# Weight-rest products of the shared gate and up: two 64-row matmuls in the two halves of the array, into two banks, for two 128-row matmuls

## The chip, the cores and the metric

The kernel runs on one core of one Trainium2 chip. The metric is the device time of one execution in microseconds (us); the time before is the median of three runs. One further execution was taken by the hardware profiler, and all rows below are from that one.

## The reference, cut to what matters

The program is a small transformer block over 16 sequences of 709 tokens with 192 features: image and text tokens, a layer of gated attention, and a feed-forward layer with eight routed experts and one shared expert. The change lies in the shared expert, which every token passes:

```python
h = h + _L0_ffn_ref(_layernorm(h), ...)

def _L0_ffn_ref(x, router_w, w_gate, w_up, w_down, ws_gate, ws_up, ws_down, sg_w, sg_b):
    ...
    shared = jax.nn.silu(x @ ws_gate) * (x @ ws_up) @ ws_down     # 192 -> 768 -> 192
    alpha = jax.nn.sigmoid(x @ sg_w + sg_b)
    return alpha * shared + (1.0 - alpha) * routed
```

`x` has 192 features per token, `ws_gate` and `ws_up` are 192 x 768 each, `ws_down` is 768 x 192.

## The kernel before, in words

The program is a chain of five stages with a barrier after each: `prepare` (tokens and weights), `attention_tables`, `tokens` (attention and routing), `experts`, and `combine`. The change lies in `combine` alone. There a step handles 256 tokens, and 45 steps (`NCH`) cover all tokens. Rings of three buffers (`RING`) lie between the engines; each engine has its own instruction stream, written out by hand with semaphores, and `pipeline` interleaves the stages of neighbouring steps.

A product in full precision is made from numbers split into a leading part and a rest, both in the type fp32r. The 192 features are 128 (`a`) and 64 (`b`). For the first 128 features the product takes three matmuls: leading weights by leading x (`wah`, `xah`), leading weights by the rest of x (`wah`, `xal`), the weights' rest by leading x (`wal`, `xah`). For the last 64 features x lies twice in one 128-row tile: `xbh` holds the leading part in rows 0 to 63 and the rest in rows 64 to 127. One matmul with the leading weights in both halves (`wbh`) makes two products at once. A last matmul with the weights' rest (`wbl`, in the trace `sgu_b_lo`) completes the group. So each output piece of 128 hidden units by 256 tokens takes five matmuls with 128 rows and 256 moving columns.

Per step there are twelve such pieces: three bank pairs `m` (`ps_g[m]` for gate, `ps_u[m]` for up), each bank with two halves `k`. That is 60 matmuls in `gate_up`, all issued from the helper `mm` (line 38). `down` follows with 24 matmuls (lines 1713 and 1715) for the step before. On ScalarE `x_lead` writes `xah` and `xbh` (lines 1599 and 1600) and `silus` reads `ps_g`; on VectorE `x_rest` writes `xal` and, into rows 64 to 127 of `xbh`, the rest (line 1646), `hiddens` reads `ps_u`, and `sums` adds everything up.

Two other places of the program use matmuls with 64 rows. In `prepare`, `embed` (line 483) alternates between rows 0 to 63 and rows 64 to 127 of the array and between two banks:

```python
last = nc.tensor.matmul(ps_emb[b % 2][:, j % 2, j // 2 * D:(j // 2 + 1) * D],
                        basinT[b % 2][j % 2 * BASIN:(j % 2 + 1) * BASIN, j // 2, :],
                        projT[j % 2 * BASIN:(j % 2 + 1) * BASIN, :], start=True, stop=True)
```

In `tokens`, groups with 128 rows (`Ma` by `x1a`) are followed by 64 rows (`Mb` by `x1b`) in one accumulation, and that by 128 rows again (`rw_a` by `x2a`). These are plain fp32, which the chip runs as two loads and two matmuls each.

Of the kernel before, what the change touches and what calls it, by code (L numbers as in the profile page):

```python
# [4 lines left out]
F32 = mybir.dt.float32  # L5
F32R = mybir.dt.float32r
# [3 lines left out]
ACT = mybir.ActivationFunctionType  # L10
ALU = mybir.AluOpType
AX = mybir.AxisListType

P = 128
B, T, D = 16, 709, 192
DA, DB = 128, D - 128
# [7 lines left out]
NE, HE, HS = 8, 192, 768  # L24
# [10 lines left out]
def mm(nc, out, pairs, start=True, stop=True):  # L35

    for n, (lhsT, rhs) in enumerate(pairs):
        last = nc.tensor.matmul(out, lhsT, rhs, start=start and n == 0, stop=stop and n == len(pairs) - 1)  # L38
    return last


def pipeline(eng, n, ring, stages, peel=1, turn=None):


    for s in range(ring * peel):
        if turn and s % ring == 0:
            turn(s // ring)
        for lag, body in stages:
            if s >= lag:
                body(s - lag, (s - lag) % ring, (s - lag) // ring)  # L50
    with eng.Fori(peel, n // ring) as i:
        if turn:
            turn(i)
        for u in range(ring):
            for lag, body in stages:
                body(ring * i + u - lag, (u - lag) % ring, i + (u - lag) // ring)
    for s in range(n, n + max(lag for lag, _ in stages)):
        if turn and s % ring == 0:
            turn(s // ring)
        for lag, body in stages:  # L60
            if s - lag < n:
                body(s - lag, (s - lag) % ring, (s - lag) // ring)
# [692 lines left out]
def done(c):  # L755

    return c + 1 + RING


def free(c):  # L760

    return c + 1
# [723 lines left out]
def combine(nc, scratch, C, W, out):  # L1486
# [4 lines left out]
    with ctx:  # L1491
        def sb(name, shape, dt=F32):
            return ctx.enter_context(nc.sbuf_tensor(name, shape, dt))

        def ring(name, shape, dt=F32):
            return [sb(f"{name}_{n}", shape, dt) for n in range(RING)]

        def pb(name, shape, dt=F32):
            return ctx.enter_context(nc.psum_tensor(name, shape, dt))

        def sem(name):
            sems.append(nc.alloc_semaphore(name))
            return sems[-1]
# [5 lines left out]
        xb = ring("xb", [P, 2 * P])  # L1509
        h2 = ring("h2c", [P, 2, D])  # L1510
        xah = ring("xah", [P, 2 * P], F32R)
        xal = ring("xal", [P, 2 * P], F32R)
        xbh = ring("xbh", [P, 2 * P], F32R)
        sg = [sb(f"sgs_{n}", [P, 4 * P]) for n in range(MP)]
        pm = [sb(f"pm_{n}", [P, 4 * P]) for n in range(MP)]
        ph = ring("ph", [P, MP, 4 * P], F32R)
# [6 lines left out]
        ps_g = [pb(f"ps_g{n}", [P, 512]) for n in range(MP)]  # L1523
        ps_u = [pb(f"ps_u{n}", [P, 512]) for n in range(MP)]
# [9 lines left out]
        s_xh, s_xl = sem("xc_lead"), sem("xc_rest")  # L1534
# [7 lines left out]
        def done3(c, m):  # L1542


            return MP * c + m + 1 + MP

        @block.sync
        def _(sp):
            def loads(c, b, r):

                sp.wait_ge(s_xl, free(c))
                sp.dma_start(xa[b][:, :], at(scratch["x2T"], c)[0:DA, :]).then_inc(s_x_in[b], 16)
                for q in (0, DB):
                    sp.dma_start(xb[b][q:q + DB, :], at(scratch["x2T"], c)[DA:D, :]).then_inc(s_x_in[b], 16)
                sp.wait_ge(s_o1, free(c))
                sp.dma_start(h2[b][:, :, :].rearrange("p a d -> p (a d)"), at(scratch["h2"], c)).then_inc(s_h2_in[b], 16)

            def store(c, b, r):

                sp.wait_ge(s_o, done(c))  # L1560
                steps = T - c * STEP if isinstance(c, int) and c == NCH - 1 else STEP
                for half in range(2):
                    dst = out.rearrange("(k a) t d -> a t k d", a=2)[half, bass.ds(c * STEP, steps), :, :]
                    sp.dma_start(dst, oo[b][0:steps * HB, half, :]).then_inc(s_o_out[b], 16)
            for b in range(RING):
                sp.sem_inc(s_o_out[b], 32)
            pipeline(sp, NCH, RING, [(0, loads), (5, store)], peel=2)

            for b in range(RING):
                sp.wait_ge(s_o_out[b], 32 * (NCH // RING) + 32)  # L1570
# [17 lines left out]
        @block.scalar  # L1588
        def _(act):

            nc.scalar.activation(th[:, :, :], C["pre"][:, :, :], ACT.Tanh, scale=0.5).then_inc(s_th, 1)
            act.sem_inc(s_xh, RING)
            for s in (s_sg, s_ph):
                act.sem_inc(s, MP)

            def x_lead(c, b, r):
                act.wait_ge(s_x_in[b], 48 * r + 48)
                act.wait_ge(s_g, done3(c - RING, MP - 1) if not isinstance(c, int) or c >= RING else 1)
                nc.scalar.activation(xah[b][:, :], xa[b][:, :], ACT.Copy)
                nc.scalar.activation(xbh[b][:, :], xb[b][:, :], ACT.Copy).then_inc(s_xh, 1)  # L1600

            def silus(c, b, r):

                for m in range(MP + 1):
                    if m < MP:
                        act.wait_ge(s_g, done3(c, m))
                        act.wait_ge(s_pm, done3(c - 1, m))
                        nc.scalar.activation(sg[m][:, :], ps_g[m][:, :], ACT.Silu).then_inc(s_sg, 1)  # L1608
                    if m == 1:

                        act.wait_ge(s_d, free(c))
                    if m > 0:
                        act.wait_ge(s_pm, done3(c, m - 1))
                        nc.scalar.activation(ph[b][:, m - 1, :], pm[m - 1][:, :], ACT.Copy).then_inc(s_ph, 1)  # L1614

            pipeline(act, NCH, RING, [(0, x_lead), (1, silus)])

        @block.vector
        def _(dve):
# [6 lines left out]
            for e in range(1, NE):  # L1626
                last = nc.vector.tensor_scalar(over[:, e, :], flat, float(e * CAP), C["jump"][:, e - 1:e], ALU.is_ge, ALU.mult)  # L1627
# [15 lines left out]
            def x_rest(c, b, r):  # L1643
                dve.wait_ge(s_xh, done(c))
                nc.vector.tensor_tensor(xal[b][:, :], xa[b][:, :], xah[b][:, :].bitcast(F32), ALU.subtract)  # L1645
                nc.vector.tensor_tensor(xbh[b][DB:P, :], xb[b][DB:P, :], xbh[b][DB:P, :].bitcast(F32), ALU.subtract).then_inc(s_xl, 1)  # L1646

            def hiddens(c, b, r):
                for m in range(MP + 1):
# [9 lines left out]
            def sums(c, b, r):  # L1659
# [17 lines left out]
                for k, s_in, s_out in ((0, s_ob, s_o2), (1, s_o2, s_o)):  # L1677
                    dve.wait_ge(s_in, done(c))
                    for half in range(2):
# [3 lines left out]
                            op0=ALU.mult, op1=ALU.add)  # L1683
                    last.then_inc(s_out, 1)
            pipeline(dve, NCH, RING, [(3, sums), (0, x_rest), (1, hiddens)])

        @block.tensor
        def _(pe):
            pe.sem_inc(s_g, MP)
            pe.sem_inc(s_d, RING)  # L1690

            def gate_up(c, b, r):
                pe.wait_ge(s_xl, done(c))
                (wah, wal), (wbh, wbl) = W["sgu_a"], W["sgu_b"]
                for m in range(MP):

                    pe.wait_ge(s_pm, done3(c - 1, m))
                    for bank, w0 in ((ps_g[m], 0), (ps_u[m], HS)):
                        for k in range(2):
                            f = slice(w0 + (2 * m + k) * P, w0 + (2 * m + k + 1) * P)  # L1700
                            last = mm(nc, bank[:, k * 2 * P:(k + 1) * 2 * P],
                                      [(wah[:, f], xah[b][:, :]), (wah[:, f], xal[b][:, :]), (wal[:, f], xah[b][:, :]),
                                       (wbh[:, f], xbh[b][:, :]), (wbl[:, f], xbh[b][:, :])])
                    last.then_inc(s_g, 1)

            def down(c, b, r):
                pe.wait_ge(s_pl, done3(c, MP - 1))
                pe.wait_ge(s_ob, done(c - 1))
                for half in range(2):
                    for m in range(2 * MP):  # L1710
                        t = slice(m % 2 * 2 * P + half * P, m % 2 * 2 * P + (half + 1) * P)

                        nc.tensor.matmul(ps_d[half][:, 0:2 * D], ph[b][:, m // 2, t], W["sdn"][:, 2 * m * D:(2 * m + 2) * D],  # L1713
                                         start=m == 0, stop=False)
                        last = nc.tensor.matmul(ps_d[half][:, 0:D], pl[b][:, m // 2, t], W["sdn"][:, 2 * m * D:(2 * m + 1) * D],  # L1715
                                                start=False, stop=m == 2 * MP - 1)
                last.then_inc(s_d, 1)
            pipeline(pe, NCH, RING, [(1, gate_up), (2, down)])
    nc.clear_and_free_semaphores(sems)
    nc.all_engine_barrier()  # L1720
# [58 lines left out]
```

## Time and profile before

| | |
|---|---|
| median of 3 runs | 1704.66 us (1701.85 to 1716.82) |
| profiled execution, its own time | 1718.9 us |
| its span, first to last instruction | 1717.0 us |
| mean granted TensorE clock over the span | 0.846 |
| PE busy / weight loads busy | 1530.3 us (89%) / 1286.8 us (75%) |
| DVE / ACT / POOL busy | 941.7 / 697.7 / 517.6 us |

PE is TensorE's matmuls, PEld its weight loads, DVE VectorE, ACT ScalarE, POOL GpSimd. A weight load and its matmul are two rows. The ends of matmuls are modelled, so the distance of two starts tells the cost of one in a stream, and its own duration does not. A row with "x8" stands for eight like instructions one after the other; its duration reaches from the first start to the last end. "64\*128" behind the names is rows by columns of the weights.

### The profile page before, as it was taken

Reading aid. Unit: us, or ns where it says so; the run is one execution under the profiler, and the core shown is the slowest. Engines: PE = TensorE matmul, PEld = TensorE weight load, DVE = VectorE, ACT = ScalarE, POOL = GpSimd, SP = SyncE. Lnnn points to the kernel's source line nnn. Section 1 sums busy time; section 2 is a strip of 40 time slices with the busy share of each in tenths; the row PEclk is TensorE's granted clock in tenths of the full one; section 3 lists DMA queues with packets and bytes.
Section 4 is the critical chain, followed back from the end, with each engine's and each line's share of the span. In section 5 each row is a group of like instructions: output and inputs, shape, how many; then the busy total and the mean of one; then the engine's idle time right before and its main releaser. Section 6 shows DMA issues by size and latency. Waiting matters only on the chain. (4 is left out here: it accounts for less than half of the span.)

```text
span 1717.0 us, 35171 instructions
## 1 busy us (share of the span) xinstructions
PE 1530.3 (89%) x8942; PEld 1286.8 (75%) x8943; DVE 941.7 (55%) x3149; ACT 697.7 (41%) x1755; POOL 517.6 (30%) x569
## 2 busy tenths in 40 slices
PE   3758679996999999999099999999699999999997
PEld 3648543493666666666088888888599999999997
DVE  1123311233455545555367777777667777777776
ACT  0122212223555546554055555555444443344432
POOL 2327400000355555555300000000044444444442
PEclk9868755555777868778599999999899999999998
DMA  9999610172444434443123333333323333333332
GB/s 169 169 210 229 133 41 1 43 234 92 130 135 149 149 124 158 132 149 120 65 83 101 100 101 100 101 100 101 101 84 103 101 100 104 104 104 101 100 103 60
DMA packets 212851, 196.88 MB, mean 115 GB/s; under 512 B 28382, under 2 KB 205324, under 8 KB 212812
## 3 DMA queue, kind: packets, MB, share of 16 engines
q1 hardware_dynamic: 170572, 142.36, 31.3%
q0 software_dynamic: 19328, 37.51, 7.7%
q10 hardware_dynamic: 22912, 16.55, 4.2%
q8 instruction: 16, 0.26, 0.1%
q14 instruction: 23, 0.19, 0.0%
HBM read 110.05 MB, written 86.27 MB: 114 GB/s over the span
## 5 line engine op out<-in xcount | busy, mean ns | idle before, releaser
L1584 POOL DMA_INDIRECT yy<-ys,sluc x180 | 195.4, 1085 | 79.6 <-issue 43.0
L923 POOL DMA_INDIRECT xs<-x2r,slu x180 | 176.1, 978 | 57.1 <-issue 56.8
L1608 ACT ACTIVATE sgs<-ps_g 128x512 f32<-128x512 f32 x135 | 80.7, 598 | 260.0 <-PE ps_u L38 260.0
L1580 POOL COPY sluc<-gidx 128x4 uint32 (+1 forms) x45 | 9.5, 211 | 565.4 <-DVE gidx L1632 399.3
L1713 PE MATMUL ps_d<-sdn,ph 128*128 128x384 f32 x540 | 157.5, 359 | 1.8 <-DVE oo L1671 1.8
L453 PE MATMUL ps_img<-tokw,img 96*98 96x192 f32 x512 | 111.7, 387 | 32.6 <-DMA img<-in_x 32.6
L1715 PE MATMUL ps_d<-sdn,pl 128*128 128x192 f32 x540 | 135.6, 251 | 0.0
L453 PEld LDWEIGHTS ps_img<-tokw,img 96*98 96x98 f32 x512 | 103.4, 264 | 41.3 <-DMA img<-in_x 28.0
L1653 DVE TENSOR_TENSOR pm<-sgs,ps_u 128x512 f32<-128x512 f32 x135 | 92.8, 687 | 61.2 <-ACT sgs L1608 59.7
L1054 DVE SCALAR_TENSOR_TENSOR h2s<-ps_o,decay,hx 128x384 f32<-128x384 f32 x45 | 27.8, 618 | 144.0 <-PE ps_o L38 136.2
L1715 PEld LDWEIGHTS ps_d<-sdn,pl 128*128 128x128 f32 x540 | 103.9, 192 | 0.0
L1713 PEld LDWEIGHTS ps_d<-sdn,ph 128*128 128x128 f32 x540 | 102.3, 189 | 2.0 <-issue 2.0
L1656 DVE TENSOR_TENSOR pl<-pm,ph 128x512 fp32r<-128x512 f32 x135 | 93.9, 695 | 4.6 <-ACT ph L1614 0.2
L1412 DVE TENSOR_TENSOR hm<-sg,ps_gu 128x384 f32<-128x384 f32 x94 | 52.0, 554 | 72.3 <-ACT sg L1340 72.3
L1614 ACT ACTIVATE ph<-pm 128x512 fp32r<-128x512 f32 x135 | 85.0, 630 | 12.4 <-DVE pm L1653 11.8
L1340 ACT ACTIVATE sg<-ps_gu 128x384 f32<-128x384 f32 x94 | 46.2, 491 | 105.6 <-PE ps_gu L38 105.6
L909 POOL TENSOR_TENSOR rp<-vp,neghalf 128x4 f32<-128x4 f32 (+1 forms) x45 | 45.4, 1009 | 144.1 <-DVE vp L1072 144.1
L38 PE MATMUL ps_g<-xah,sgu_a_hi 128*128 128x256 f32 x270 | 76.3, 282 | 11.4 <-DVE xbh L1646 11.4
L985 ACT ACTIVATE x1a<-ps_x 128x256 f32<-128x256 f32 x45 | 17.2, 383 | 162.7 <-PE ps_x L1156 162.7
L1155 PE MATMUL ps_x<-ident,x 128*128 128x128 f32 x180 | 66.0, 381 | 14.7 <-ACT x L953 12.7
L1433 PE MATMUL ps_xT<-ident,xt 128*128 128x128 f32 x188 | 51.3, 300 | 30.8 <-DVE turn_e L1395 16.2
L1680 DVE SCALAR_TENSOR_TENSOR oo<-yy,gates,oo 128x192 f32<-128x192 f32 x180 | 67.2, 415 | 15.9 <-DVE oo L1671 8.8
(292 smaller groups left out, 4710.7 us busy)
## 6 DMA issues: line engine op xcount, KB each, us to landing
xt<-xs SPq DMA_DIRECT2D x188, 96.0 KB
ys<-y SPq DMA_DIRECT2D x188, 96.0 KB
img<-in_x SPq DMA_DIRECT2D x48, 196.0 KB
img<-in_x SPq DMA_DIRECT2D x48, 189.0 KB
h<-hbuf SPq DMA_DIRECT2D x45, 192.0 KB, 2.7
kqvo<-kqvo SPq DMA_DIRECT2D x45, 192.0 KB
h<-h2s SPq DMA_DIRECT2D x45, 192.0 KB, 2.9
h2c<-h SPq DMA_DIRECT2D x45, 192.0 KB, 2.4
```

What stands on the lines that cost most here:

```text
L38: last = nc.tensor.matmul(out, lhsT, rhs, start=start and n == 0, stop=stop and n == len(pairs) - 1)
L453: last = nc.tensor.matmul(ps_img[b % 2][0:98, g * D:(g + 1) * D], px, tokw[:, j, :], start=j == 0, stop=j == 7)
L923: nc.gpsimd.indirect_dma_start(scratch["xs"], bass.IndirectOffsetOnAxis(ap=slu[b][:, j:j + 1], axis=0), x2r[b][:, j // 2, :], None).then_i ...
L1155: nc.tensor.transpose(out[:, half * P:(half + 1) * P], x[:, half, 0:DA], ident[:, :])
L1584: nc.gpsimd.indirect_dma_start(yy[b][:, j, :], None, scratch["ys"], bass.IndirectOffsetOnAxis(ap=slu[b][:, j:j + 1], axis=0)).then_inc(s_y ...
L1608: nc.scalar.activation(sg[m][:, :], ps_g[m][:, :], ACT.Silu).then_inc(s_sg, 1)
L1614: nc.scalar.activation(ph[b][:, m - 1, :], pm[m - 1][:, :], ACT.Copy).then_inc(s_ph, 1)
L1653: nc.vector.tensor_tensor(pm[m][:, :], sg[m][:, :], ps_u[m][:, :], ALU.mult).then_inc(s_pm, 1)
L1656: nc.vector.tensor_tensor(pl[b][:, m - 1, :], pm[m - 1][:, :], ph[b][:, m - 1, :].bitcast(F32), ALU.subtract).then_inc(s_pl, 1)
L1680: last = nc.vector.scalar_tensor_tensor(out=oo[b][:, half, :], in0=yy[b][:, 2 * half + k, :], scalar=C["gates"][:, bass.ds(2 * c + half, 1 ...
L1713: nc.tensor.matmul(ps_d[half][:, 0:2 * D], ph[b][:, m // 2, t], W["sdn"][:, 2 * m * D:(2 * m + 2) * D], start=m == 0, stop=False)
L1715: last = nc.tensor.matmul(ps_d[half][:, 0:D], pl[b][:, m // 2, t], W["sdn"][:, 2 * m * D:(2 * m + 1) * D], start=False, stop=m == 2 * MP - 1)
```

## The change

The weights' rest of the last 64 features (`wbl`) needs only the leading part of x, so only 64 rows of that matmul carry a product that counts. After the change this matmul uses 64 rows. The gate's uses rows 0 to 63 of the array, the up's rows 64 to 127. To have the leading part of x in both halves, ScalarE writes it into rows 0 to 63 of `xbh` and into rows 64 to 127 of a new tile `xbd`, with two instructions instead of one, and VectorE subtracts from `xbd`. The loops over gate/up and `k` change places: for each `k`, the four 128-row matmuls of the gate, the four of the up, and then the two 64-row matmuls, the first into `ps_g[m]`, the second into `ps_u[m]`. The number of matmuls stays 60 per step.

```diff
         xbh = ring("xbh", [P, 2 * P], F32R)
+        xbd = ring("xbd", [P, 2 * P], F32R)
...
                 nc.scalar.activation(xah[b][:, :], xa[b][:, :], ACT.Copy)
-                nc.scalar.activation(xbh[b][:, :], xb[b][:, :], ACT.Copy).then_inc(s_xh, 1)
+                nc.scalar.activation(xbh[b][0:DB, :], xb[b][0:DB, :], ACT.Copy)
+                nc.scalar.activation(xbd[b][DB:P, :], xb[b][DB:P, :], ACT.Copy).then_inc(s_xh, 1)
...
-                nc.vector.tensor_tensor(xbh[b][DB:P, :], xb[b][DB:P, :], xbh[b][DB:P, :].bitcast(F32), ALU.subtract).then_inc(s_xl, 1)
+                nc.vector.tensor_tensor(xbh[b][DB:P, :], xb[b][DB:P, :], xbd[b][DB:P, :].bitcast(F32), ALU.subtract).then_inc(s_xl, 1)
...
-                    for bank, w0 in ((ps_g[m], 0), (ps_u[m], HS)):
-                        for k in range(2):
-                            f = slice(w0 + (2 * m + k) * P, w0 + (2 * m + k + 1) * P)
-                            last = mm(nc, bank[:, k * 2 * P:(k + 1) * 2 * P],
-                                      [(wah[:, f], xah[b][:, :]), (wah[:, f], xal[b][:, :]), (wal[:, f], xah[b][:, :]),
-                                       (wbh[:, f], xbh[b][:, :]), (wbl[:, f], xbh[b][:, :])])
+                    for k in range(2):
+                        banks = [(bank[:, k * 2 * P:(k + 1) * 2 * P], slice(w0 + (2 * m + k) * P, w0 + (2 * m + k + 1) * P))
+                                 for bank, w0 in ((ps_g[m], 0), (ps_u[m], HS))]
+                        for out, f in banks:
+                            mm(nc, out, [(wah[:, f], xah[b][:, :]), (wah[:, f], xal[b][:, :]), (wal[:, f], xah[b][:, :]),
+                                         (wbh[:, f], xbh[b][:, :])], stop=False)
+
+                        for (out, f), x, rows in zip(banks, (xbh[b], xbd[b]), (slice(0, DB), slice(DB, P))):
+                            last = nc.tensor.matmul(out, wbl[rows, f], x[rows, :], start=False, stop=True)
                     last.then_inc(s_g, 1)
```

On TensorE, in the first step of `combine`, this stood in the program before, from the gate's second half (`k` = 1) into the up's first half. A row gives the output, the moving and the stationary operand (`sgu_a_hi` is `wah`, `sgu_a_lo` is `wal`, `sgu_b_hi` is `wbh`, `sgu_b_lo` is `wbl`) and the output's size:

```order
L38 MATMUL ps_g<-xah,sgu_a_hi 128x256
L38 MATMUL ps_g<-xal,sgu_a_hi 128x256
L38 MATMUL ps_g<-xah,sgu_a_lo 128x256
L38 MATMUL ps_g<-xbh,sgu_b_hi 128x256
L38 MATMUL ps_g<-xbh,sgu_b_lo 128x256
L38 MATMUL ps_u<-xah,sgu_a_hi 128x256
L38 MATMUL ps_u<-xal,sgu_a_hi 128x256
L38 MATMUL ps_u<-xah,sgu_a_lo 128x256
L38 MATMUL ps_u<-xbh,sgu_b_hi 128x256
L38 MATMUL ps_u<-xbh,sgu_b_lo 128x256
```

On TensorE, at the same place, this stands there after the change, from the second matmul of the step to the first of the next half:

```order
L38 MATMUL ps_g<-xal,sgu_a_hi 128x256
L38 MATMUL ps_g<-xah,sgu_a_lo 128x256
L38 MATMUL ps_g<-xbh,sgu_b_hi 128x256
L38 MATMUL ps_u<-xah,sgu_a_hi 128x256
L38 MATMUL ps_u<-xal,sgu_a_hi 128x256
L38 MATMUL ps_u<-xah,sgu_a_lo 128x256
L38 MATMUL ps_u<-xbh,sgu_b_hi 128x256
L1710 MATMUL ps_g<-xbh,sgu_b_lo 128x256
L1710 MATMUL ps_u<-xbd,sgu_b_lo 128x256
L38 MATMUL ps_g<-xah,sgu_a_hi 128x256
```

The two products with `sgu_b_lo` have moved next to each other, behind the eight others of their `k`; they are the two with 64 rows (the size printed is that of the output, which stays).

On ScalarE, in the third step, this stood there before (numbers are those of the ring buffers and banks):

```order
L1599 ACTIVATE xah_2<-xa_2 128x256
L1600 ACTIVATE xbh_2<-xb_2 128x256
L1608 ACTIVATE sgs_0<-ps_g0 128x512
L1608 ACTIVATE sgs_1<-ps_g1 128x512
L1614 ACTIVATE ph_1<-pm_0 128x512
```

On ScalarE, at the same place, this stands there after the change:

```order
L1602 ACTIVATE xah_2<-xa_2 128x256
L1603 ACTIVATE xbh_2<-xb_2 64x256
L1604 ACTIVATE xbd_2<-xb_2 64x256
L1612 ACTIVATE sgs_0<-ps_g0 128x512
L1612 ACTIVATE sgs_1<-ps_g1 128x512
L1618 ACTIVATE ph_1<-pm_0 128x512
```

One instruction has come in ahead of the silus of the step before; the rest keeps its order.

## Rows read from the trace of the kernel before

**Rows 1.** The page: busy time of PE; the chain that ended last.

```profile
PE 1530.3 (89%) x8942; PEld 1286.8 (75%) x8943; DVE 941.7 (55%) x3149; ACT 697.7 (41%) x1755; POOL 517.6 (30%) x569
...
PE ps_g L38 9%; PE ps_u L38 9%; PE ps_d L1713 6%; PE ps_d L1715 3%; DVE over L1630 0%; DVE over L1627 0%; DVE oo L1664 0%; DVE oo L1671 0%; DVE oo L1680 0%; DVE xbh L1646 0%; DVE xal L1645 0%; DVE gates L1639 0%; DVE gidx L1632 0%; DVEq L1491 0%; DVE gates L1634 0%
```

**Rows 2.** Stretches: length, busy us of each engine (count), granted clock, DMA share, GB/s.

```profile
450.00:650.00 200.00, 200.00 (x893) 135.33 (x893) 107.44 (x765) 105.03 (x281) 107.72 (x109) 0.76 0.43 139
900.00:1200.00 300.00, 288.58 (x1844) 267.38 (x1844) 214.36 (x462) 170.24 (x461) 0.00 (x0) 1.00 0.34 101
1250.00:1700.00 450.00, 450.00 (x3702) 450.00 (x3701) 338.51 (x697) 184.61 (x354) 199.22 (x218) 1.00 0.36 100
```

**Rows 3.** The chain in order of time (start us, us): combine's steps.

```profile
1243.19 2.50 PE ps_g L38 x10
...
1262.42 1.17 PE ps_g L38 x10
1272.64 1.17 PE ps_g L38 x10
...
1298.80 1.14 PE ps_u L38 x10
...
1691.93 1.17 PE ps_g L38 x10
```

**Rows 4.** Tile xbh: duration ns min/median/max, first and last start; last, who waited for it.

```profile
L38 PE MATMUL ps_g<-xbh,sgu_b_lo x270: 276/276/415, 1244.2 to 1697.4; 128*128 128x256 f32 x135
L38 PE MATMUL ps_u<-xbh,sgu_b_lo x270: 276/276/415, 1246.3 to 1698.5; 128*128 128x256 f32 x135
```

**Rows 5.** Timeline (start us, us), tokens: 128 rows, then 64 rows, then 128.

```profile
695.63 0.33 PE L38 MATMUL ps_o<-Ma,x1a 128*128 128x192 f32 x1
695.63 0.19 PEld L38 LDWEIGHTS ps_o<-Ma,x1a 128*128 128x128 f32 x1
...
695.79 0.33 PE L38 MATMUL ps_o<-Ma,x1a 128*128 128x192 f32 x1
696.05 0.43 PE L38 MATMUL ps_o<-Mb,x1b 64*128 64x192 f32 x1
696.05 0.18 PEld L38 LDWEIGHTS ps_o<-Mb,x1b 64*128 64x128 f32 x1 [0.23 <-issue]
...
696.32 0.32 PE L38 MATMUL ps_o<-Mb,x1b 64*128 64x192 f32 x1
696.57 0.28 PE L38 MATMUL ps_lg<-rw_a,x2a 128*128 128x9 f32 x1
696.57 0.19 PEld L38 LDWEIGHTS ps_lg<-rw_a,x2a 128*128 128x128 f32 x1 [0.23 <-issue]
```

**Rows 6.** Timeline, prepare's embed: 128 rows, then lower and upper 64 alternating.

```profile
52.24 0.27 PE L474 MATMUL ps_tT<-ident,basin 128*128 128x128 f32 x1
...
52.44 0.43 PE L483 MATMUL ps_emb<-projT,basinT 64*128 64x192 f32 x2
52.44 0.19 PEld L483 LDWEIGHTS ps_emb<-projT,basinT 64*128 64x128 f32 x2 [0.17 <-issue]
...
52.44 0.92 PE L483 MATMUL ps_emb<-projT,basinT 64*128 64x192 f32 x8
```

**Rows 7.** Timeline, combine: fp32r matmuls and their loads in the stream.

```profile
1395.46 0.28 PE L38 MATMUL ps_g<-xah,sgu_a_lo 128*128 128x256 f32 x1
1395.46 0.19 PEld L38 LDWEIGHTS ps_g<-xbh,sgu_b_hi 128*128 128x128 f32 x1
...
1395.58 0.28 PE L38 MATMUL ps_g<-xbh,sgu_b_hi 128*128 128x256 f32 x1
1395.58 0.19 PEld L38 LDWEIGHTS ps_g<-xbh,sgu_b_lo 128*128 128x128 f32 x1
```

**Rows 8.** Groups of combine: count, busy us, mean ns, idle before, releaser.

```profile
L1608 ACT ACTIVATE sgs<-ps_g 128x512 f32<-128x512 f32 x135 | 80.7, 598 | 260.0 <-PE ps_u L38 260.0
L1600 ACT ACTIVATE xbh<-xb 128x256 fp32r<-128x256 f32 x45 | 18.1, 403 | 0.0
...
L1646 DVE TENSOR_TENSOR xbh<-xb,xbh 64x256 fp32r<-64x256 f32 x45 | 19.0, 422 | 0.6
```

## The prediction

> **What bounds the kernel now.** I read the page first. PE is the busiest engine, and the chain that ended last runs, in its last part, through the gate, up and down matmuls of the last stage and through almost nothing else [rows 1]. Since matmul ends are modelled, 89% busy alone proves nothing. So the next view is the last stage by itself: from 1250 to 1700 us PE and its weight loads are busy 450.00 of 450.00 us at a granted clock of 1.00 (the 2.4 GHz level), VectorE 338.51, ScalarE 184.61 and GpSimd 199.22 us [rows 2]. The chain in order of time tells the same: each step starts with ten matmuls into the gate's bank, and from the start at 1262.42 us to that at 1691.93 us there are 42 steps, so a step takes 429.51 / 42 = 10.23 us [rows 3]. Ten matmuls in the middle of a step take 1.14 us, so one costs 0.114 us [rows 3]; 60 of them are 6.8 us, and the down's 24 the other 3.4. The stage is bound by TensorE, and time that the change adds to or takes from TensorE there is added to or taken from the end one to one, 45 times.
>
> **What a step's matmuls are before.** The rest-of-weights matmuls stand in the stream 270 times for the gate and 270 times for the up, with 128 rows [rows 4]: 6 pairs per step in 45 steps. In the stream a weight load is hidden: the load of the next matmul starts with the current one, and the matmul follows 0.11 to 0.12 us later [rows 7]. A pair costs 2 x 0.114 = 0.23 us.
>
> **What the change adds: two halves that run side by side.** The trace has this form once, in the embedding, in fp32. There two 64-row matmuls, lower rows and upper rows into two banks, both start at 52.44 us, the two ending within 0.43 us, and so do their two loads within 0.19 us [rows 6]. Eight such matmuls take 0.92 us in all: 0.43 for the first two, 0.16 for each further pair. One 128-row fp32 matmul of the same 192 columns in the attention stage also costs 0.16 us (starts at 695.63 and 695.79) [rows 5]. So a pair costs what one full matmul costs, loads included; the second starts under 0.01 us after the first. Carried over to fp32r with 256 columns, a pair takes 0.114 + 0.007 us where two took 0.228: a gain of 0.107 us per pair, and 270 x 0.107 = 28.9 us in all, if nothing else happened.
>
> The Trainium skill states the same in "TensorE: Matmul & The Clock Gate", Part 3 (Packing small matmuls): row tiles run concurrently, and a packed group spans one matmul's duration plus about 4 ns for each further tile. By that rule alone the sum would be a gain of 270 x (0.114 - 0.004) = 29.7 us, an estimate from that page and [rows 3]. Inside a run of 64-row matmuls the embedding's rows agree with it, with under 10 ns from the first to the second.
>
> **What the change adds: a switch from 128 to 64 rows and back.** Here such a run is two matmuls long, so its way in and its way out are taken for every pair. The same trace shows what this costs. In the attention stage two matmuls with 128 rows start at 695.63 and 695.79 us, 0.16 apart. Next come 64 rows in the same accumulation, same engine, no new operand to wait for: the first starts only at 696.05, 0.26 after the last, and its weight load starts at that same 696.05 and not one matmul ahead [rows 5]. The matmul then takes 0.43 us where its neighbours take 0.33, and the second one starts at 696.32, 0.27 later in place of 0.16 [rows 5]. So there are two losses. First, the load waits until the last matmul has nearly left the array: it starts 0.07 us before that matmul's modelled end (695.79 + 0.33 - 696.05). Second, the load itself, some 0.10 us, is no longer hidden. Two starts that would take 0.32 us take 0.53: the switch costs 0.21 us by starts, and 0.10 + 0.10 = 0.20 by the two parts. The way back is the same: from the last 64-row matmul at 696.32 to the load and start of the next 128-row matmul at 696.57 are 0.25 us [rows 5]. The embedding's entry agrees: the last 128-row matmul starts at 52.24 and takes 0.27, the first loads come at 52.44, again 0.07 before its end, and the first two matmuls take 0.43 [rows 6].
>
> For fp32r with 256 columns no row shows a switch, so I carry it over by the part that stays the same in both places, the distance to the modelled end. A matmul there takes 0.276 us [rows 4]. The first load after a switch would start 0.276 - 0.07 = 0.206 us after the last matmul's start, where the next matmul starts at 0.114 in the stream: a loss of 0.09, and the bare load adds 0.10. That is 0.19 per switch; by starts it was 0.21; I take 0.20.
>
> **The sum.** Each pair now has a switch ahead and one behind: the four matmuls of the next `k`, the next bank pair or the down all have 128 rows. Per pair: 2 x 0.20 - 0.107 = 0.29 us more than before. With 270 pairs that is 78.3 us; a step goes from 10.23 to 11.97 us. The bounds: 0.19 per switch gives 0.273 and 74 us, 0.21 gives 0.313 and 85 us. If fp32r does not let the halves run side by side, the 0.107 is lost too: 270 x 0.40 = 108 us. From below, a switch that hides its loads, or costs nothing, is treated under the rivals.
>
> A rule of the Trainium skill bears on the second part of the switch: "TensorE: Matmul & The Clock Gate", Part 2 (step 1, LDWEIGHTS), says that TensorE pulls a weight load ahead of running matmuls where the row groups do not conflict or the load goes into the background buffer. By that rule the bare loads would vanish from the sum. In the stream the rows agree with it [rows 7]; at the switch from 128 to 64 rows they do not, load and matmul start together [rows 5, 6], and I follow the rows.
>
> **The other edits.** ScalarE gets one instruction more per step: two of 64 rows where one of 128 rows took 0.403 us [rows 8]. VectorE's 64-row subtraction of the same 256 elements takes 0.422 us, no less than a full one would, so I count half the rows at the full price: 45 x 0.40 = 18 us more of ScalarE. It lies beside TensorE: ScalarE idles 260.0 us of the stage in wait of the up's matmuls [rows 8], and x is made a step ahead of its use. Were that cover gone, it would cost those 18 us. What stands behind the new instruction on ScalarE is the silu of the step before; who waits for that is VectorE's product and then the down matmuls, which come a whole gate-up later. VectorE's two subtractions keep their cost. With gate and up interleaved by `k`, both banks of a pair still come free and are handed on by one signal after the last matmul, as before. All of this I put at nothing.
>
> The sum against the profiled execution: 1718.9 + 78.3 = 1797.2 us. That execution lies 14 us above the median of the runs, so the forecast for a median is 1704.66 + 78.3 = 1783.0 us, a factor of 1.046.
>
> **The rivals.** First, the other side: the switch costs nothing in fp32r, with the loads drawn ahead and no wait for the array to empty. Then only the gain of side-by-side matmuls is left: 1704.66 - 28.9 = 1675.8 us. The price of a switch decides it: the change is faster only if one switch costs less than 0.107 / 2 = 0.054 us. For it speaks only that no row shows a switch in fp32r; against it, that the change of the row count in the fp32 rows costs nearly four times that. Chance 0.04. Second, the emptying stays but the loads are hidden, which is what the skill's rule on pulled-ahead loads would give: a switch then costs 0.10, a pair 0.20 - 0.107 = 0.093, in all 25 us and 1729.8 us. Against it stands that load and matmul start together in both places [rows 5, 6]. Chance 0.05. Third, the change doesn't do what it says: the halves run one after the other in fp32r, and 108 us come on top: 1812.7 us. For it speaks that only plain fp32 shows the halves side by side; against it, that fp32r uses the same loads of 0.19 us [rows 6, 7]. Chance 0.10. Fourth, the thinner stream lets the granted clock fall to the 1.2 GHz level: ten matmuls took 2.50 us at the start of the stage against 1.14 [rows 3], so a whole stage of 460 us would more than double, to over 2160 us. The attention stage, full of switches, has a mean of 0.76, but the expert stage holds 1.00 with PE idle for 11 of 300 us and weight loads busy 267 [rows 2], and here the stream stays denser than there. Chance 0.02.
>
> **How the numbers follow.** The forecast has the remaining 0.79. Its own bounds are 74 to 85 us on runs from 1701.85 to 1716.82: 1776 to 1802. I reach up to the third rival at 1813 and a little below the first bound, for a switch in fp32r that was priced from fp32: 1770 to 1814. About 1% is what a measurement of this kernel can tell from no change. Faster by over 1% is the first rival, 0.04; within 1% would need a pair that nearly balances, between the first two rivals, 0.02; slower by over 1% has all the rest, 0.94.
>
> **What would show it.** In the changed kernel's trace the lower and upper 64-row matmuls should start within 0.01 us of each other, their loads should start together some 0.21 us after the last 128-row matmul and at the same time as their matmuls, and the next 128-row load 0.21 us plus the bare load after that. The step should be near 11.97 us, VectorE and ScalarE should have the same busy time as before but for 18 us on ScalarE, and the idle time ahead of the silus should grow by about the 78 us. Loads of the 64-row matmuls that start ahead of the last 128-row matmul's end minus 0.07 would prove the sum wrong; so would a step at or under 10.23 us, or a granted clock under 1.00 in the stage.

## The result, and the profile after

The changed kernel takes 1783.91 us (median of 4 runs, 1779.22 to 1794.61) against 1708.53 us of the kernel before in the same comparison (4 runs, 1701.85 to 1716.82). The ratio is 1.0444 with a 95% interval of 1.0387 to 1.0501: slower, as forecast. In this document a median is over all executions of a kernel, while a ratio leaves out the few that ran in a slower state.

The page of the changed kernel, with the same parts as in [rows 1]: busy times, and the chain that ended last.

```profile
PE 1603.6 (90%) x8942; PEld 1291.9 (73%) x8943; DVE 941.4 (53%) x3149; ACT 718.5 (40%) x1800; POOL 500.9 (28%) x569
...
PE ps_g L38 10%; PE ps_u L38 7%; PE ps_d L1720 6%; PE ps_g L1710 5%; PE ps_d L1722 3%; DVE over L1634 0%; DVE over L1631 0%; DVE oo L1668 0%; DVE oo L1675 0%; DVE oo L1684 0%; PE ps_u L1710 0%; DVE xbh L1650 0%; DVE xal L1649 0%; DVE gates L1643 0%; DVE gidx L1636 0%
```

TensorE's matmuls are 73 us longer busy and their count is the same, 8942. The weight loads are busy for as long as before (1286.8 us, [rows 1]) in a longer span: they have gaps now. Line 1710 is that of the two 64-row matmuls. The stretch of the last stage that answers to the third line of [rows 2]:

```profile
1250.00:1750.00 500.00, 500.00 (x3504) 436.07 (x3503) 322.65 (x670) 191.38 (x373) 173.67 (x209) 1.00 0.31 87
```

TensorE is still what the stage waits for, at a granted clock of 1.00. But its weight loads, busy for 450.00 of 450.00 us before, leave 64 of 500 us empty. The chain in order of time (start us, us, what), to be laid beside [rows 3], first at the stage's start and then two steps near its end:

```profile
1228.00 1.22 PE ps_g L38 x4
...
1742.67 0.49 PE ps_g L38 x4
1743.16 0.47 PE ps_u L38 x4
1743.63 0.31 PE ps_g L1710
1743.94 0.67 PE ps_g L38 x4
1744.62 0.45 PE ps_u L38 x4
1745.07 0.31 PE ps_g L1710
1745.38 0.65 PE ps_g L38 x4
1746.04 0.45 PE ps_u L38 x4
1746.49 0.31 PE ps_g L1710
1746.80 0.65 PE ps_g L38 x4
...
1754.66 0.49 PE ps_g L38 x4
```

A step is 1754.66 - 1742.67 = 11.99 us; before it was 10.23. One `k` of one bank pair, from 1745.38 to 1746.80, takes 1.42 us for its ten matmuls where it took 1.14 [rows 3]. Four 128-row matmuls in the stream take 0.45 us. The first four after a pair take 0.65, and the two of the pair take 0.31 together.

The stage began at 1228.00 us of a span of 1779.9 us, so it took 551.9 us; before it began at 1243.19 of 1717.0 us and took 473.8 [rows 3]. The difference is 78.1 us. The stages ahead were 15.2 us shorter in this execution, with no change in them. This first part differs from one execution to the next: in the profiles told of below, whose kernels all share it, the last stage starts between 1243 and 1251 us. So the experiments are compared by the step as well, which does not contain it.

One pair in the timeline (start us, us), fp32r, the form that no row of before showed:

```profile
1401.13 0.28 PE L38 MATMUL ps_u<-xah,sgu_a_lo 128*128 128x256 f32 x1
1401.14 0.19 PEld L38 LDWEIGHTS ps_u<-xbh,sgu_b_hi 128*128 128x128 f32 x1
...
1401.25 0.28 PE L38 MATMUL ps_u<-xbh,sgu_b_hi 128*128 128x256 f32 x1
...
1401.45 0.18 PEld L1710 LDWEIGHTS ps_g<-xbh,sgu_b_lo 64*128 64x128 f32 x1
1401.45 0.38 PE L1710 MATMUL ps_g<-xbh,sgu_b_lo 64*128 64x256 f32 x1
1401.46 0.18 PEld L1710 LDWEIGHTS ps_u<-xbd,sgu_b_lo 64*128 64x128 f32 x1
1401.46 0.38 PE L1710 MATMUL ps_u<-xbd,sgu_b_lo 64*128 64x256 f32 x1
1401.77 0.19 PEld L38 LDWEIGHTS ps_g<-xah,sgu_a_hi 128*128 128x128 f32 x1
1401.77 0.38 PE L38 MATMUL ps_g<-xah,sgu_a_hi 128*128 128x256 f32 x1
...
1401.99 0.28 PE L38 MATMUL ps_g<-xal,sgu_a_hi 128*128 128x256 f32 x1
```

In the stream a load runs a whole matmul ahead (1401.14 for the matmul at 1401.25). At the change to 64 rows it does not: load and matmul both start at 1401.45, 0.20 us after the last matmul. The matmul takes 0.38 us in place of 0.28, as it waits for its load. The upper half follows within 0.01 us. The way back has the same shape: load and matmul at 1401.77, 0.31 after the pair's start (0.20 plus the pair's own bare load), 0.38 us long.

The groups on ScalarE in the last stage (count, busy us, mean ns, idle before, releaser), for [rows 8]:

```profile
L1612 ACT ACTIVATE sgs<-ps_g 128x512 f32<-128x512 f32 x135 | 81.0, 600 | 318.5 <-PE ps_u L1710 289.6 <-DVE pm L1657 28.9
L1604 ACT ACTIVATE xbd<-xb 64x256 fp32r<-64x256 f32 x45 | 18.6, 414 | 0.5
...
L1603 ACT ACTIVATE xbh<-xb 64x256 fp32r<-64x256 f32 x45 | 18.1, 402 | 0.0
```

The two halves cost 402 and 414 ns where the whole took 403: half the rows cost the full price, 18.6 us more in all.

### The profile page after: what moved, and what is told of

It reads as the page before. It is cut to its first block and busy times, and to the rows that moved or that the text cites. A ratio compares the mean times of both kernels' runs of the same rounds, so it can differ in the third digit from the quotient of the medians.

```text
span 1779.9 us, 35216 instructions
## 1 busy us (share of the span) xinstructions
PE 1603.6 (90%) x8942; PEld 1291.9 (73%) x8943; DVE 941.4 (53%) x3149; ACT 718.5 (40%) x1800; POOL 500.9 (28%) x569
## 5 line engine op out<-in xcount | busy, mean ns | idle before, releaser
L1612 ACT ACTIVATE sgs<-ps_g 128x512 f32<-128x512 f32 x135 | 81.0, 600 | 318.5 <-PE ps_u L1710 289.6
L1587 POOL DMA_INDIRECT yy<-ys,sluc x180 | 178.5, 992 | 79.7 <-issue 43.0
L1720 PE MATMUL ps_d<-sdn,ph 128*128 128x384 f32 x540 | 161.1, 366 | 1.8 <-DVE oo L1675 1.8
L453 PE MATMUL ps_img<-tokw,img 96*98 96x192 f32 x512 | 107.2, 375 | 25.2 <-DMA img<-in_x 25.2
L453 PEld LDWEIGHTS ps_img<-tokw,img 96*98 96x98 f32 x512 | 99.8, 263 | 32.7 <-DMA img<-in_x 21.9
L38 PE MATMUL ps_g<-xah,sgu_a_hi 128*128 128x256 f32 x270 | 100.4, 372 | 11.4 <-DVE xbh L1650 11.4
L1710 PE MATMUL ps_g<-xbh,sgu_b_lo 64*128 64x256 f32 x270 | 102.8, 381 | 0.0
L1710 PE MATMUL ps_u<-xbd,sgu_b_lo 64*128 64x256 f32 x270 | 102.8, 381 | 0.0
L1618 ACT ACTIVATE ph<-pm 128x512 fp32r<-128x512 f32 x135 | 85.0, 630 | 12.8 <-DVE pm L1657 11.7
L38 PEld LDWEIGHTS ps_g<-xah,sgu_a_hi 128*128 128x128 f32 x270 | 50.7, 188 | 40.5 <-DVE xbh L1650 11.7
```

The lines of the kernel that those rows point to most:

```text
L453: last = nc.tensor.matmul(ps_img[b % 2][0:98, g * D:(g + 1) * D], px, tokw[:, j, :], start=j == 0, stop=j == 7)
L1587: nc.gpsimd.indirect_dma_start(yy[b][:, j, :], None, scratch["ys"], bass.IndirectOffsetOnAxis(ap=slu[b][:, j:j + 1], axis=0)).then_inc(s_y ...
L1710: last = nc.tensor.matmul(out, wbl[rows, f], x[rows, :], start=False, stop=True)
```

## The experiments

All six kernels are edits of the changed kernel. A run of 64-row matmuls is a stretch of them with no 128-row matmul in between. The table has what they gave; the ratio is to the kernel before in the same comparison, the step and the length of the last stage (first gate matmul to the end of the span) are from the profiles.

| kernel | pairs per step | runs of 64-row matmuls per step | step, us | last stage, us | ratio (95%) |
|---|---|---|---|---|---|
| before | 0 | 0 | 10.23 | 473.8 | 1 |
| changed | 6 | 6 | 11.99 | 551.9 | 1.0444 (1.0387 to 1.0501) |
| order_only | 0 | 0 | 10.23 | 473.4 | 1.0029 (0.9990 to 1.0069) |
| lower_only | 6, one after the other | 6 | 12.77 | 589.0 | 1.0716 (1.0663 to 1.0768) |
| three_runs | 6 | 3 | 10.75 | 496.6 | 1.0120 (1.0072 to 1.0167) |
| two_runs | 6 | 2 | 10.57 | 490.7 | 1.0131 (1.0031 to 1.0231) |
| one_run | 6 | 1 | 9.95 | 462.1 | 0.9937 (0.9897 to 0.9977) |
| rows96 | 0 (96 rows) | 0 | 10.37 | 479.1 | 1.0034 (0.9986 to 1.0081) |

**Is it the 64 rows at all?** order_only keeps the new order, the new tile and ScalarE's extra instruction, and gives both matmuls 128 rows again.

```diff
-                        for (out, f), x, rows in zip(banks, (xbh[b], xbd[b]), (slice(0, DB), slice(DB, P))):
-                            last = nc.tensor.matmul(out, wbl[rows, f], x[rows, :], start=False, stop=True)
+                        for out, f in banks:
+                            last = nc.tensor.matmul(out, wbl[:, f], xbh[b][:, :], start=False, stop=True)
```

> The changed kernel with its new order and its two ScalarE instructions, but both rest-of-weights matmuls with 128 rows on xbh again. Theory (the switch of the row count sets the loss): no switch is left, so the time is that of the kernel before, 1708.5 us within 0.5%, the step 10.23 us, weight loads hidden. Rival (the new order of gate and up, or ScalarE's extra instruction, carries part of the loss): above 1720 us, with TensorE idle or a longer step.

The chain in order of time shows two step starts:

```profile
1307.95 0.49 PE ps_g L38 x4
1309.13 0.45 PE ps_g L38 x4
...
1318.18 0.49 PE ps_g L38 x4
```

The step is 10.23 us again, and the ratio's interval contains 1. The order, the tile and ScalarE's 18.6 us cost nothing that can be measured; the whole loss hangs on the two matmuls having 64 rows.

**What is side by side worth?** lower_only puts both 64-row matmuls into rows 0 to 63.

```diff
-                        for (out, f), x, rows in zip(banks, (xbh[b], xbd[b]), (slice(0, DB), slice(DB, P))):
-                            last = nc.tensor.matmul(out, wbl[rows, f], x[rows, :], start=False, stop=True)
+                        for out, f in banks:
+                            last = nc.tensor.matmul(out, wbl[0:DB, f], xbh[b][0:DB, :], start=False, stop=True)
```

> The changed kernel with both 64-row matmuls in rows 0 to 63, so that they cannot run side by side. Theory: the two switches stay and the 0.107 us of a pair are lost, 270 x 0.395 = 107 us above before, 1815 us, step near 12.6 us; the second load is hidden behind the first matmul. Rival (the second half of the array gives nothing in fp32r, the pair's time is that of the switch): the same as the changed kernel, 1784 us.

One pair of it in the timeline:

```profile
1404.31 0.28 PE L38 MATMUL ps_u<-xbh,sgu_b_hi 128*128 128x256 f32 x1
1404.52 0.18 PEld L1710 LDWEIGHTS ps_g<-xbh,sgu_b_lo 64*128 64x128 f32 x1
1404.52 0.38 PE L1710 MATMUL ps_g<-xbh,sgu_b_lo 64*128 64x256 f32 x1
...
1404.63 0.19 PEld L1710 LDWEIGHTS ps_u<-xbh,sgu_b_lo 64*128 64x128 f32 x1
1404.75 0.27 PE L1710 MATMUL ps_u<-xbh,sgu_b_lo 64*128 64x256 f32 x1
1404.95 0.19 PEld L38 LDWEIGHTS ps_g<-xah,sgu_a_hi 128*128 128x128 f32 x1
1404.95 0.38 PE L38 MATMUL ps_g<-xah,sgu_a_hi 128*128 128x256 f32 x1
```

The switches are the same, 0.21 and 0.20 us to the next load. But the pair now holds the array from 1404.52 to 1404.95, 0.43 us, where it was 0.31: side by side is worth about 0.12 us per pair. The step is 0.78 us longer than the changed kernel's, 0.13 per pair, so the rival falls. The time is higher than the 1815 us I expected: 1832.82 us. The last stage is 115 us longer than before and not 107, so 8 us of the excess lie in it, 0.17 us per step; the rest lies outside it. The 0.17 us are mostly in the 128-row matmuls. Many stretches of them are spaced at 0.117 us and not 0.113, as this line of its chain shows, of which the last section tells:

```profile
1301.99 0.47 PE ps_u L38 x4
```

The 33 spacings of a step that lie inside such stretches average 0.117 us by the starts in the trace, against 0.113 before (0.13 us of the 0.17) and 0.114 in the changed kernel. So 0.10 of the 0.78 us are not the pairs', and side by side is worth 0.68 / 6 = 0.11 us by the step.

**Is it lost per switch or per pair?** three_runs and one_run keep all six pairs and lessen the switches. In these kernels no bank holds two unfinished groups at a time: the 64-row matmuls of `k` = 0 end their groups, and those of `k` = 1, right behind, open theirs. three_runs does this in each bank pair:

```diff
+                for m in range(MP):
+                    pe.wait_ge(s_pm, done3(c - 1, m))
+                    full(m, 0, True, False)
+                    rests(m, 0, False)
+                    rests(m, 1, True)
+                    full(m, 1, False, True).then_inc(s_g, 1)
```

The definitions of the helpers and the lines that they replace are left out here. `full(m, k, start, stop)` issues the eight 128-row matmuls of a `k`, and `rests(m, k, start)` its 64-row pair.

> All six pairs of a step stay, but the pair of k = 0 (which ends its groups) and the pair of k = 1 (which now opens its groups) stand next to each other, so a step has three runs of four 64-row matmuls in place of six runs of two. Theory (each run costs two switches, 0.395 us by the trace of the changed kernel, and each pair saves 0.108): a step 3 x 0.395 - 6 x 0.108 = 0.54 us longer than before, in all 24 us, 1733 us. Rival (what is lost is lost with each 64-row pair, as its loads are never hidden): still 1784 us.

one_run does it once per step:

```diff
+                for m in range(MP):
+                    pe.wait_ge(s_pm, done3(c - 1, m))
+                    full(m, 0, True, False)
+                for k in range(2):
+                    for m in range(MP):
+                        rests(m, k, k == 1)
+                for m in range(MP):
+                    full(m, 1, False, True).then_inc(s_g, 1)
```

> The groups of k = 0 of all three bank pairs first, then all twelve 64-row matmuls of the step in one run (six that end the groups of k = 0, six that open those of k = 1), then the rest of k = 1. Theory: 1 x 0.395 - 6 x 0.108 = -0.25 us per step, 45 steps, 11 us below before: 1697 us, a ratio of 0.993. Rival of the pairs: 1784 us. A second rival: the three hidden blocks are now handed on late and the three banks are asked for early, so TensorE waits for VectorE's products at the start of a step: idle time ahead of the first 128-row matmuls, and a time at or over 1708.5 us.

The chains in order of time, two step starts of each; three_runs:

```profile
1301.64 0.49 PE ps_g L38 x4
1303.02 0.65 PE ps_g L38 x4
1304.12 0.45 PE ps_g L38 x4
...
1312.39 0.49 PE ps_g L38 x4
```

And one_run:

```profile
1262.73 0.49 PE ps_g L38 x4
...
1272.68 0.49 PE ps_g L38 x4
```

three_runs took 1728.71 us, where 1733 was expected and 1784 by the rival. With six, three and one run the steps are 11.99, 10.75 and 9.95 us: a run costs 1.24 / 3 = 0.41 and 0.80 / 2 = 0.40 us. Carried on to no run at all that would be 9.54 us, 0.69 below the kernel before, or 0.115 per pair: about the full matmul (0.114) that a pair saves. Loss per run and gain per pair are apart, and the rival that charges each pair falls. Inside one_run's run, the timeline shows why:

```profile
1404.46 0.28 PE L38 MATMUL ps_u<-xbh,sgu_b_hi 128*128 128x256 f32 x1
1404.67 0.18 PEld L1712 LDWEIGHTS ps_g<-xbh,sgu_b_lo 64*128 64x128 f32 x1
1404.67 0.38 PE L1712 MATMUL ps_g<-xbh,sgu_b_lo 64*128 64x256 f32 x1
...
1404.78 0.19 PEld L1712 LDWEIGHTS ps_g<-xbh,sgu_b_lo 64*128 64x128 f32 x1
1404.78 0.19 PEld L1712 LDWEIGHTS ps_u<-xbd,sgu_b_lo 64*128 64x128 f32 x1
...
1404.89 0.27 PE L1712 MATMUL ps_g<-xbh,sgu_b_lo 64*128 64x256 f32 x1
1404.89 0.27 PE L1712 MATMUL ps_u<-xbd,sgu_b_lo 64*128 64x256 f32 x1
...
1405.01 0.27 PE L1712 MATMUL ps_g<-xbh,sgu_b_lo 64*128 64x256 f32 x1
```

Only the first pair waits for its loads. The next loads start at 1404.78, while the first pair runs, and from the second pair on the pairs follow at 0.11 to 0.12 us (1404.89, 1405.01). one_run is the one version that beats the kernel before: 1701.40 us against 1706.05, ratio 0.9937 with an interval below 1. That gain is small beside the scatter of single executions (1685.55 to 1711.37 us); the firmer evidence is the last stage, 11.7 us shorter where 11 was expected. Late hand-over of the hidden blocks did not hold TensorE up: the step is 9.95 us, where 10.23 - 0.25 = 9.98 was expected without such a wait.

**How far does that carry?** two_runs ends the groups of `k` = 0 in one run and those of `k` = 1 in another.

```diff
+                for m in range(MP):
+                    rests(m, 0, False)
+                for m in range(MP):
+                    full(m, 1, True, False)
+                for m in range(MP):
+                    rests(m, 1, False).then_inc(s_g, 1)
```

> The groups of k = 0 of all three bank pairs, then their six 64-row matmuls, then the groups of k = 1 and theirs: two runs of six per step. From the steps of 11.99, 10.75 and 9.95 us with six, three and one run, a run costs 0.41 us, so the theory gives a step of 9.95 + 0.41 = 10.36 us and 45 x 0.13 = 6 us above before, 1712 us. Rival (handing on the three hidden blocks late, which this kernel does even more than the one with one run, makes TensorE wait): a step above 10.4 us with idle time on TensorE at the start of a step.

It took 1732.38 us beside 1718.12 of the kernel before in its comparison, with a wide interval of the ratio (1.0031 to 1.0231); its last stage is 16.9 us longer, where 6 was expected. The step is 10.57 us, above the 10.4 that I had given the rival, but the rival's idle time is not there: in the stretch from 1300 to 1600 us TensorE is busy throughout.

```profile
1300.00:1600.00 300.00, 300.00 (x2389) 284.72 (x2388) 214.63 (x457) 122.87 (x252) 115.89 (x142) 1.00 0.36 100
```

The first four matmuls of a step take 0.50 us, and in one_run 0.49. Instead four 128-row matmuls in its stream take 0.47 us and not 0.45, as its chain shows beside three_runs' line at 1304.12 above:

```profile
1308.96 0.50 PE ps_g L38 x4
...
1309.92 0.47 PE ps_g L38 x4
...
1310.87 0.47 PE ps_g L38 x4
```

The 41 spacings of a step that lie inside such stretches average 0.118 us by the starts in the trace, against 0.113 in one_run: 0.18 of the missing 0.21 us. So this forecast missed by a cause that neither theory had.

**Any row count, or 64 against 128?** rows96 gives both matmuls 96 rows.

```diff
-                            last = nc.tensor.matmul(out, wbl[rows, f], x[rows, :], start=False, stop=True)
+                            last = nc.tensor.matmul(out, wbl[0:96, f], xbh[b][0:96, :], start=False, stop=True)
```

> The changed kernel with both rest-of-weights matmuls on rows 0 to 95 of xbh; it leaves out the product of the weights' rest with the rest of x for half of the 64 features. Theory (it is the change between 128 and 64 rows of the array that costs, not a matmul with fewer rows): 96 rows run as the full array does, the loads stay hidden, the step is 10.23 us and the time that of the kernel before, 1706 us. Rival (any change of the row count empties the array and bares the load): six switches of 2 x 0.2 us per step, 107 us above before, 1813 us, since both matmuls use the same rows.

The tile's rows show the 96-row matmuls and their loads (duration ns min/median/max, first and last start):

```profile
L1710 PEld LDWEIGHTS ps_g<-xbh,sgu_b_lo x270: 187/188/331, 1245.0 to 1705.2; 96*128 96x128 f32 x135
L1710 PE MATMUL ps_g<-xbh,sgu_b_lo x270: 279/280/415, 1245.2 to 1705.3; 96*128 96x256 f32 x135
```

A matmul of 280 ns has no bare load in it (the 64-row ones took 380). The ratio's interval contains 1, and the step is 0.14 us longer, not 2.4. So 96 rows cost no switch, and 64 rows do; no other count was tried here. The 0.14 us lie mostly at the 96-row matmuls themselves, 0.02 us per pair: the spacings within a pair and just behind it are 0.117 to 0.122 us by the starts in the trace, as in these four matmuls right behind one.

```profile
1308.35 0.47 PE ps_g L38 x4
```

## Why the prediction came out, point by point

**The bound** held: TensorE is busy for 500.00 of 500.00 us, and the stage grew one to one.

**Side by side in fp32r** held: starts 0.01 us apart, loads too. The gain was put a little too low, at 0.107 us per pair; the three kernels with six, three and one run give 0.115, lower_only 0.11 to 0.12. The 0.007 us that the prediction added to a pair's 0.114 is not there: inside one_run's run the pairs follow as closely as full matmuls do.

**The switch** held, in both its parts and in size. Predicted: the load 0.206 us after the last matmul's start and 0.10 us bare. Measured: 0.20 us, and 0.380 against 0.276 us of duration. A switch was put at 0.20 us; a run with its two switches costs 0.40 to 0.41. The distance to the modelled end was the right thing to carry over from fp32 to fp32r. In the Trainium skill, "TensorEngine Tiling (Array Packing)", Tiling Modes (Key Properties) says that a change of the tiling mode drains TensorE while tiles within a mode load and multiply independently. The timelines of the changed kernel and of one_run agree with both halves: 0.20 us from the last matmul to the next load at a switch, and 0.01 us between the starts of a pair.

**The pulled-ahead load.** The second rival, a switch with hidden loads, had 1729.8 us. At every switch shown here the load starts with its matmul, so the rows decided rightly. The Trainium skill, "TensorE: Matmul & The Clock Gate", Part 2 (step 1, LDWEIGHTS), has TensorE pull a load ahead of running matmuls where the row groups do not conflict or the load goes into the background buffer. Inside a run and in the 128-row stream the rows agree with it; at the switches no load is pulled ahead.

**The sum** held for the stage: 78.3 us predicted, 78.1 measured; step 11.97 predicted, 11.99 measured; median 1783.0 predicted, 1783.91 measured. It did not hold for the profiled execution: I had 1797.2 us, and it took 1782.45. The term that was wrong is the base. I added the loss to the own time of one execution, whose earlier stages happened to be 15.2 us longer than in the next. Two of the close agreements are in part luck. The medians are 0.9 us apart, but the kernel before, measured beside the changed one, has a median of 1708.53 us and not 1704.66, so the difference of the medians is 75.4 us. And by three_runs and one_run a run costs 0.40 us and a pair saves (0.28 + 0.40) / 6 = 0.113, which would give a step of 10.23 + 6 x 0.287 = 11.95 us. The measured step has 0.04 us more, most of it from the slower spacing told of in the last section. So a gain put too low and a spacing that was not in the sum nearly cancel.

**The other edits** cost nothing, as order_only shows, and ScalarE's extra work is 18.6 us against 18. One sign that I named was mis-sized: the idle time ahead of the silus was to grow by about 78 us and grew by 318.5 - 260.0 = 58.5 us. ScalarE's new instruction lies in that same idle time, and 78.1 - 18.6 = 59.5. I had both numbers and did not take one from the other.

**The rivals.** The free switch (1675.8 us) would have needed a switch under 0.054 us; it costs four times that. The serial halves (1812.7 us) are what lower_only built by hand, 1832.82 us. The granted clock stayed at 1.00 from 1250 to 1750 us.

## What to carry to other kernels

Two matmuls in the halves of the array do run in the time of one, but the way into such a run and out of it cost 0.20 us each here. With 0.115 us saved per pair, a run must hold at least four pairs to gain (0.41 / 0.115 = 3.6). That is an estimate: runs of four or five pairs were not built, and two_runs shows that the slower spacing can take 0.2 us per step on top. So gather the half-array matmuls of many groups into one run, ending some groups and opening others. To price a switch, look for one anywhere in the trace, in another type if need be, and read two things: how far ahead of its matmul the load starts, and how much longer that matmul is.

## What the runs showed that was not expected

The stream of 128-row fp32r matmuls has two spacings, about 0.113 and 0.117 us. A stretch mostly keeps one of them until the next break: in the changed kernel the first `k` of each step takes 0.47 us for four matmuls and the others 0.45, but for the first steps of the stage; in two_runs all do 0.47; in one_run 0.45, save for the first few of a step. At 48 such matmuls a step this is worth up to 0.2 us per step, 9 us in all. It is most of what lower_only and two_runs took beyond the theory.

One pattern holds in all eight profiles, in every step that has down products ahead of it. Where the last matmuls ahead of the down products have 64 or 96 rows (changed, lower_only, two_runs, rows96), the next step opens with the slower spacing. Where they have 128 rows (before, order_only, three_runs, one_run), it settles at the faster one within a few matmuls. No run was made to test this, and what sets the spacing stays open.
